# One line of pair steps for the second self attention and the second cross attention of a decoder kernel

## The edit

a1 and x1 become one line of sixteen items, `second_line`. `side` functions of every engine insert a1's post work and x1's query projection and split, per chunk, at fixed steps counted from a1's first (`second_base`). `post_a1` is `streamed` now: it uses the ring for its projection, bank 7 for its turns, and takes moments per chunk. `project_alone` projects the queries into bank 7. The output biases are added per chunk and signalled per chunk, x1's at step 50 + 16c. POOL's and SP's waits for x1's values and rows move into the items. The diff is cut; behind `second_base` its pieces are, in this order, the `side` functions of SP, PE (whole; the two lines, their waits and the "after" part are removed there), ACT, DVE and POOL.

```diff
+    def project_alone(self, pe, n):
+        g, nc, j = self.g, self.g.nc, self.jobs[n]
+        bank = g.line.bank7(pe, self.r1_ready.at(n + 1))
+        nc.tensor.matmul(bank[:, :], j["w"][0], j["src"], start=True, stop=True).then_inc(self.projected.sem, 1)
...
-        post_a1 = Post(g, "pa1", core_a1, g.w("a1_o"), bias=True)
+        post_a1 = Post(g, "pa1", core_a1, g.w("a1_o"), bias=True, streamed=True)
...
+        core_x1.values_ready = lambda pool, no: pool.wait_ge(*split_x1_keys.v_ready.at(NC))
+        core_x1.rows_written = lambda sp, no, n: n == "q" and split_x1.wait_job(sp, no // 2)
...
+        second_line = core_a1.items + core_x1.items
+        second_base = 8 * second_line[0].k
...
-            line.sync(sp, core_a1.items)
-            def first_loads():
-                line.first_loads(sp, core_x1.items)
-            split_x1.sync(sp, first_loads)
-            split_x1.wait_written(sp)
-            line.sync(sp, core_x1.items)
+            def side(step):
+                for c in range(NC):
+                    if step == second_base + 51 + 16 * c:
+                        split_x1.write(sp, c)
+            line.sync(sp, second_line, side)
...
+            def side(step):
+                for c in range(NC):
+                    at = step - second_base - 16 * c
+                    if at == 37:
+                        post_a1.turn(pe, c)
+                    if at == 39:
+                        post_a1.project(pe, c)
+                    if at == 45:
+                        post_a1.turn_x(pe, c)
+                    if at == 47:
+                        pe.wait_ge(*post_a1.xt_ready.at(c + 1))
+                        split_x1.project_alone(pe, c)
+                post_x1.run("tensor", pe, step)
+            line.tensor(pe, second_line, side)
...
+                    if at == 37:
+                        post_a1.copy(act, c)
+                    if at == 43:
+                        post_a1.norm(act, c)
+                    if at == 45:
+                        post_a1.copy_x(act, c)
+                    if at == 47:
+                        split_x1.first_part(act, c)
+                    if at == 49:
+                        split_x1.second_part(act, c)
...
+                    if at == 39:
+                        post_a1.add(dve, c)
+                    if at == 41:
+                        post_a1.take_moments(dve, c)
+                    if at == 47:
+                        split_x1.first_rest(dve, c)
...
+                    if at == 49:
+                        split_x1.third_part(pool, c)
+                    if at == 50:
+                        pool.wait_ge(*post_a1.xt_turned.at(c + 1))
+                        post_x1.add_bias(pool, g.row("x1_bo"), c)
```

More of the change, by code:

```diff
@@ L367, in source @@
         j = self.jobs[n]
-        return self.g.fbuf[n % 2][:, :] if j["kind"] == "rope" else j["src"]
+        return {"rope": self.g.fbuf[n % 2][:, :], "psum": self.g.bank[7][:, :], "sbuf": j["src"]}[j["kind"]]
     def first_part(self, act, n):
@@ L376, in first_part @@
             act.wait_ge(*self.rotated.at(n + 1))
+        if self.jobs[n]["kind"] == "psum":
+            act.wait_ge(*self.projected.at(n + 1))
         self.g.nc.scalar.copy(self.part(n, 0), self.source(n)).then_inc(self.s1_ready.sem, 1)
@@ L974, in run, with add_bias @@
             pass
-    def add_bias(self, pool, bias):
+    def add_bias(self, pool, bias, c):
         g, nc = self.g, self.g.nc
[L979 to L982, removed]
+        x = g.X[:, c * TC:(c + 1) * TC, :]
+        nc.gpsimd.tensor_tensor(x, x, bias.unsqueeze(1).to_broadcast([P, TC, D]), ALU.add).then_inc(self.biased.sem, 1)
     def turn(self, pe, c):
@@ L1017, in add @@
         g, nc = self.g, self.g.nc
-        if self.bias and c == 0:
-            dve.wait_ge(*self.biased.at(1))
+        if self.bias:
+            dve.wait_ge(*self.biased.at(c + 1))
         if self.w is not None:
@@ L2383, in _, with side @@
             gauss.scalar(act)
-            line.scalar(act, core_a1.items, lambda step: post_a1.run("scalar", act, step))
-            post_a1.run("scalar", act, "after", split_x1.scalar_steps(act))
-            line.scalar(act, core_x1.items, lambda step: post_x1.run("scalar", act, step))
+            def side(step):
+                for c in range(NC):
+                    at = step - second_base - 16 * c
+                    if at == 37:
[8 more added lines that the diff above has]
+                        split_x1.second_part(act, c)
+                post_x1.run("scalar", act, step)
+            line.scalar(act, second_line, side)
             post_x1.run("scalar", act, "after")
@@ L2440, in _, with side @@
             gauss.vector(dve)
-            line.vector(dve, core_a1.items, lambda step: post_a1.run("vector", dve, step))
-            post_a1.run("vector", dve, "after", split_x1.vector_steps(dve))
-            line.vector(dve, core_x1.items, lambda step: post_x1.run("vector", dve, step))
+            def side(step):
+                for c in range(NC):
+                    at = step - second_base - 16 * c
+                    if at == 39:
[4 more added lines that the diff above has]
+                        split_x1.first_rest(dve, c)
+                post_x1.run("vector", dve, step)
+            line.vector(dve, second_line, side)
             def steps():
@@ L2501, in _, with side @@
             pool.wait_ge(*depths.post.xt_turned.at(NC))
-            post_a1.add_bias(pool, g.row("a1_bo"))
+            for c in range(NC):
+                post_a1.add_bias(pool, g.row("a1_bo"), c)
             ready()
[L2504 to L2512, removed]
+            def side(step):
+                for c in range(NC):
+                    at = step - second_base - 16 * c
+                    if at == 49:
[3 more added lines that the diff above has]
+                        post_x1.add_bias(pool, g.row("x1_bo"), c)
+            line.gpsimd(pool, second_line, side)
             experts.scatter(pool, post_x1.normed)
```

## What the kernel has to compute

```python
x = _layernorm(x + _L0_attn_ref(x, Wq, Wk, Wv, Wo))            # a0: rotary self attention
x = _layernorm(x + _L0_xattn_ref(x, ctx, ctx))                 # x0: causal cross attention with alibi
x = _layernorm(x + _L0_ffn_ref(x, ...))                        # f0: 64 selected tokens get attention and an MLP
x = _layernorm(x + _L1_attn_ref(x, ...))                       # a1: self attention with a Gaussian bias
x = _layernorm(x + _L1_xattn_ref(ctx, ctx, x, mask, ...))      # x1: cross attention, queries from x
x = _layernorm(x + _L1_ffn_ref(x, ...))                        # mixture of 8 experts, 2 per token
```

```python
# a1, per head:  scores = q k^T / sqrt(8) + G;  ctx = softmax(scores) v;  out = ctx @ wo + bo
x = layernorm(x + out)
# x1, per head:
q = x @ Wq.T;  k, v = ctx_1024 @ Wk.T, ctx_1024 @ Wv.T
energy = where(mask == 0, -1e20, q k^T)
out = softmax(energy / sqrt(8)) v @ Wo.T + bo
```

## The kernel as it stood

| what | value |
|---|---|
| three runs | 1016.09, 1018.94, 1019.32 us; median 1018.94 |
| span of the profiled execution | 1016.3 us |
| mean granted PE clock | 0.839 |
| PE busy | 787.6 us (77%), 7086 instructions |
| DVE busy | 628.6 us (62%) |
| ACT busy | 508.2 us (50%) |
| POOL busy | 182.5 us (18%) |
| a1's last exponential starts at | 631.53 us |
| x1's first maxima start at | 667.45 us |

### Its profile

One profiled execution on the slowest core, in us unless ns is written; L12 is line 12 of the kernel. 1 busy time (PEld: TensorE's weight loads), 2 busy tenths in 40 slices (PEclk: granted clock), 3 DMA queues, 4 the chain that ended last, 5 costly groups with the idle time before them and its releaser, 6 DMA issues.

```text
span 1016.3 us, 20624 instructions
## 1 busy us (share of the span) xinstructions
PE 787.6 (77%) x7086; PEld 426.8 (42%) x7109; DVE 628.6 (62%) x2000; ACT 508.2 (50%) x867; POOL 182.5 (18%) x313
## 2 busy tenths in 40 slices
PE   2787898889996638866659999559999846999960
PEld 1232333444443414443413334313333435999950
DVE  2587987676755814246268994368887345555567
ACT  1157786556564312406417876506566524666630
POOL 2241211011110201001301110121000032602324
PEclk8698998999997765767658999659999957999985
DMA  5466541322120222001522210152110151212212
GB/s 131 114 203 177 155 119 49 115 64 64 51 81 1 63 63 50 2 1 47 140 63 71 73 35 2 37 132 68 51 49 3 57 216 40 90 48 60 75 46 66
DMA packets 76074, 75.57 MB, mean 74 GB/s; under 512 B 21376, under 2 KB 65152, under 8 KB 75216
## 3 DMA queue, kind: packets, MB, share of 16 engines
q1 hardware_dynamic: 73504, 67.18, 23.3%
q0 software_dynamic: 2480, 7.21, 2.1%
HBM read 50.66 MB, written 23.13 MB: 73 GB/s over the span
## 4 chain that ended last, share of the span: by engine, by line
PE 62%; DVE 18%; issue 6%; ACT 4%; POOL 4%; DMA 4%; SPq 2%; POOLq 0%; DVEq 0%; ACTq 0%
PE PS L648 12%; PE PS L582 12%; PE PS L1807 8%; PE PS L599 7%; DVE MS L753 5%; PE PS L662 4%; PE PS L1817 4%; PE PS L589 3%; PE PS L326 2%; POOL experts_x L1718 1%; PE PS L1012 1%; DVE Y L748 1%; DVE CX L770 1%; ACT X L1047 1%; PE PS L173 1%
## 5 line engine op out<-in xcount | busy, mean ns | idle before, releaser
L753 DVE TENSOR_REDUCE MS<-PS 128x2 f32<-128x512 f32 (+2 forms) x448 | 249.2, 591 | 122.1 <-PE PS L599 68.2
L711 ACT ACTIVATE BIG<-PS 128x1024 f32<-128x1024 f32 (+2 forms) x288 | 260.0, 907 | 85.5 <-PE PS L589 45.2
L582 PE MATMUL PS<-BIG 62*128 62x256 bf16 (+1 forms) x1088 | 205.9, 285 | 91.8 <-DVE MS L753 30.4
L589 PE MATMUL PS<-BIG 64*128 64x256 bf16 (+1 forms) x1088 | 187.1, 273 | 1.3 <-DMA BIG<-MT 1.3
L648 PE MATMUL PS<-BIG,VA 128*32 128x256 f32 (+1 forms) x2176 | 170.1, 386 | 1.8 <-ACT OT L704 1.8
L582 PEld LDWEIGHTS PS<-BIG 62*128 62x128 bf16 x1088 | 68.1, 96 | 235.6 <-issue 120.5
L704 ACT COPY OT<-PS 128x256 f32<-128x256 f32 (+1 forms) x144 | 51.9, 360 | 106.1 <-PE PS L648 106.1
L1807 PE MATMUL PS<-OT,VA 128*128 128x128 f32 x736 | 96.3, 278 | 0.4 <-ACT OT L1864 0.4
L1807 PEld LDWEIGHTS PS<-OT,VA 128*128 128x128 f32 x736 | 91.0, 195 | 0.7 <-ACT OT L1864 0.7
L817 POOL CAST MB<-MS 128x16 bf16<-128x16 f32 (+1 forms) x72 | 16.0, 222 | 383.0 <-DVE MS L753 191.8
L648 PEld LDWEIGHTS PS<-BIG,VA 128*32 128x32 f32 x2176 | 43.8, 110 | 73.6 <-issue 63.2
(11 more groups left out here) (223 smaller groups left out, 1091.8 us busy)
## 6 DMA issues: line engine op xcount, KB each, us to landing
rows_q<-parts SPq DMA_DIRECT2D x32, 192.0 KB, 2.1
rows_k<-parts SPq DMA_DIRECT2D x32, 192.0 KB, 2.1
BIG<-rows_q SPq DMA_DIRECT2D x64, 96.0 KB
BIG<-rows_k SPq DMA_DIRECT2D x64, 96.0 KB
BIG<-in_ex_w SPq DMA_DIRECT2D x3, 2048.0 KB, 11.8
BIG<-rows_q SPq DMA_DIRECT2D x64, 64.0 KB
BIG<-rows_k SPq DMA_DIRECT2D x64, 64.0 KB
OT<-experts_x SPq DMA_DIRECT2D x46, 64.0 KB
```

The source lines that it names most:

```text
L582: return nc.tensor.matmul(bank[:, first:first + kw], g.Q6[b.buf][rows, u, qt * P:(qt + 1) * P], g.K6[b.buf][rows, u, 0:kw], start=start, s ...
L589: return nc.tensor.matmul(g.bank[2 * (v % 2) + a][:, core.offset[kt]:core.offset[kt] + n], g.K6[b.buf][rows, v, kt * P:(kt + 1) * P], g.Q6 ...
L711: nc.scalar.activation(g.PT[v // 2 % 2][:, 2 * (v % 2):2 * (v % 2) + 2, 0:w], g.bank2[v % 2][:, :, 0:w], ACT.Exp, scale=SCALE).then_inc(se ...
L753: nc.vector.tensor_reduce(g.MS[:, 0:n, a, u], self.ring_bank["mx", step, a][:, 0:n * w] .rearrange("p (n k) -> p n k", n=n), axis=AX_X, op ...
```

## Forecast, written ahead of the run

PE was taken to set the cross attention's pace, PE and VectorE the self attention's; only the gap between them could go. 53.0 less 2.6 less 33.6 is 16.8 us off 1018.9: 1002 us, range 992 to 1012.

## Measured

The edit saved 1.3% of the run time.

| | us |
|---|---|
| before, median of the runs beside the change | 1018.68 (1016.09 to 1019.32) |
| after, median of 4 runs | 1006.75 (998.64 to 1011.6) |
| ratio, 95% interval | 0.9868 (0.9825 to 0.9911) |
| profiled execution of after | 998.64, its span 996.8, clock 0.853 |

A forecast was written before the change was run, and what follows sets the result against it.

The forecast's parts named there:

- Gap removed: Between self and cross attention, exponentials 63 to 74: eleven steps at 1.7 us replace 71.68 us, saving 53.0.
- fill given back: Cross attention's first steps, now full beside the self attention's values and contexts: 54 steps take 103.7 us, not 101.09; minus 2.6.
- Inserted work: Post work and query work at steps 37 + 16c and on: 8.4 us a chunk, four times 33.6.
- The parts agree: Check on the first line's chunk 3: PE 2.5 and VectorE 5.0 us add up to 7.5, against 7.2 measured.
- Sum: Whole kernel: 50.4 us gained less 33.6 for the chunks, 16.8 us off, giving 1002 us.
- low bound: The forecast's own fast end: steps at 1.66 us instead of 1.7 and 7.2 a chunk give 996 us.
- Rival 1: Clock falls behind addition, moments and remainder of each chunk; two more falls cost 3.0 us a chunk: 1014 us, chance 0.11.
- Rival 2: Each chunk's work runs in series across engines, 13.9 us a chunk, so slower: 1024 us, chance 0.05.
- Rival 3: Chunks use idle VectorE time in the cross attention, costing only about 5 us each: 989 us, chance 0.08.
- Rival 4: Late query rows make PE stand at step 112 or 64, losing some 16 us: 1018 us, chance 0.03.
- At nothing: Inserted ScalarE work (4.0 us a chunk), GpSimd's and SP's work, hidden in idle time and charged no cost.
- the sign of an error: Over steps 37 to 101, a mean PE clock below 0.85 would show the prediction wrong.

The follow-up runs named there:

- nothing_inserted: Changed kernel without the second self attention's post work and its query work (cross attention reads the first line's query rows): 970.9 us, ratio 0.9513 to the kernel before.
- pool_both: Changed kernel with statistics on VectorE at steps 40 and 41 and the moments' chain of small operations on GpSimd, in both lines: 986.01 us, ratio 0.967.
- before_again: The kernel before the change, unaltered, profiled in one more execution: 1015.78 us.
- no_query: Changed kernel without the second line's query projection, its split and its write; the cross attention reads the first layer's query rows: 1001.11 us.
- no_moments: Changed kernel without computing the moments in the four inserted chunks, one small operation giving the signal instead: 985.09 us, ratio 0.9656 to the kernel before.
- pool_late: As pool_both, with norm, turn of X and its copy one step later, and in the first line the split's first part: 989.36 us, ratio 0.9695.
- pool_chain: Changed kernel with statistics on VectorE at steps 40 and 41 and the moments' chain of small operations on GpSimd, second line only: 994.43 us, ratio 0.975.
- again: The changed kernel as it is, measured in five further rounds: 1005.92 us, ratio 0.9869 to the kernel before.

## Review

### Why the prediction was right, point by point

The forecast was 1002 us in 992 to 1012, faster with 0.89. It came out faster, at 1006, inside the range and 4 us above the forecast.

- *Gap removed, 53.0*, and *fill given back, 2.6*: net 50.4 forecast, 50.5 in nothing_inserted. The seam of nothing_inserted, 19.00, takes off 71.68 - 19.00 = 52.7; the 2.1 between this and 50.5 are the fill, a half microsecond less than forecast. A step of the seam took 1.73 us (1.7 forecast) with VectorE busy 17.74 of the 19.00 us and PE 17.04, so its pace lay near VectorE's floor and not at PE's 1.92, as assumed.
- *Inserted work, 8.4 a chunk*: 8.8. By parts: the moments 4.95, the query part 1.65 (forecast 0.9 for the projection, 0.3 for bank 7 and 0.69 for the remainder, 1.9), all else about 2.2. The four chunks, as blocks of after less blocks of nothing_inserted, cost 8.0, 8.8, 8.6 and 9.7. The query part came out 0.25 a chunk below its 1.9, the rest 0.6 above the 6.5 that the forecast leaves for it. A likely part of this is the fall of the clock that came along with the first line's 7.2: chunk 3 there had a short fall, and here two are short (3.4 us) and two long (6.8). The trace of before had a long one too, in chunk 1 of its first line:

```profile
157.00:163.00 6.00, 4.58 (x34) 1.25 (x34) 3.84 (x9) 2.35 (x5) 0.57 (x3) 0.50 0.32 86
```

  What a long fall costs more than a short one: 1.15 us by pool_both (2.49 less 1.34); 1.2 by chunk 3 of the first line, 35.22 us in before with a short fall and 36.45 in before_again with a long one; about 0.7 in this line, by the chunk costs of after less those of no_query (0.8, 2.3, 1.1, 2.3), whose falls are swapped. So with four short falls the line would be some 1.3 to 2.3 us shorter (an estimate), about the 1.5 by which the chunks exceed the forecast. All falls together are 2 x 1.34 + 2 x 2.49 = 7.7 of the 35.1 us by pool_both's prices (an estimate, rather high, since the long ones here begin earlier in the pause); the moments' 19.8 less the four pauses, 13.7 in sum, leave 6.1.
- *"The parts agree", 7.5 against 7.2*: this check of the prediction agreed by luck. Its parts hold no fall of the clock, which it says is inside the 7.2, and they assume that nothing overlaps. no_moments shows that something does: PE 2.5 + 0.9 and VectorE's 1.4 for addition and remainder are 4.8 a chunk, and 3.85 was paid. The two errors have opposite signs; the forecast rested on the measured block, so it did not suffer.
- *Sum*: 16.8 off forecast, 15.3 to 15.5 off in the line, in two executions of each kernel. The difference of 1.4 is the chunks' alone. (The forecast's low bound comes to 997 by its own terms, not 996.)
- *Median*: 12 to 13 us off. The intervals of the two ratios, 9 to 18 us, hold the line's 15.4. Outside the line the two executions of before differ by 2.3 us and those of after by 6.6 (span less line: 784.7 and 782.3 before, 780.6 and 787.2 after); the Gaussian stage at 24 or 30 us makes up 5.6 of the 6.6. Behind the line's last exponential both executions of after take 0.9 us more than those of before (212.6 and 213.1 against 211.7 and 212.2). Whether the remaining 2 to 3.5 us of the medians are the spread or a small real cost outside the line stays open.
- *Rival 1, the clock falls at three places of each chunk, 1014*: no. One fall a chunk, at the pause for the moments; at the pauses of 0.3 to 0.5 at the addition and in bank 7 there is none. The rule that the Trainium skill gives (TensorE: Matmul & The Clock Gate, "HAM oscillation — how this bites in real kernels") agrees with this trace as far as the long pauses go: each of the four is paid for anew. Its own case is a kernel with a long wait for DMA in every tile, so it does not speak for a pause of half a microsecond, and the prediction read more into it than it states.
- *Rival 2, all in series, 1024*: no wait of PE at the turn of X in the changed kernel, chunks far below 12.6. pool_late shows that such a wait exists a step away: 6.6 us in sum, in a line that took 5.4 us more than pool_chain's, two falls of the clock included.
- *Rival 3, the work finds idle time, 989*: no; without the moments it would have been near, with 3.85 a chunk. *Rival 4, the line does not close up*: no, the seam is 22.34 with its share of chunk 2 and without the 11 us wait of PE.
- *At nothing*: ScalarE's norm and copies and SP's and GpSimd's work were hidden, as said, but for one wait of PE of 0.5 us for rows of the maxima in after, which again does not have. A mean clock of 0.95, 0.90, 0.96, 0.92 over the four blocks is above the 0.85 named as the sign of an error.

What the prediction did not ask is whether a chunk has to cost this. More than half of its price is one operation group of VectorE that PE waits for, and cutting it up or moving it gave back 9.4 to 14.1 us of 35.

### What to carry to other kernels

A hole between two stages can be closed by running them as one line, and the saving can be read beforehand from the gap less the steps that will stand there; what has to stand between the steps then decides how much is kept. When two banks tie PE to VectorE, as here, what is put between VectorE's steps becomes a pause of PE (0.5 us at an addition, 3.7 at the moments), and a long one is paid a second time by the clock. So put such work in in pieces (here chunks whose pauses stayed at 1.1 us had no fall, and one of 1.6 was still followed by one), or give a chain of small operations to an idle engine, and look whether its consumer then waits.

### What the runs showed of the hardware

- Half-clock stretches within the second line lasted about 3.4 or about 6.8 us, at pauses of 1.60 to 3.74 us. Pauses of 2.9 to 3.7 us gave either length: short, long, short, long in both executions of after; long, short, long, short in no_query. In these three the long ones began 1.3 to 2.0 us before PE resumed, the short ones 0.5 to 0.9 after. Why is not shown.
- By pool_both a short one cost 1.34 us and a long one 2.49. An engine that is busy throughout would lose half of the time at half clock, 1.7 and, since 0.7 us of the long one lay in the pause, 3.1 (estimates); the prices are less.
- A pause does not always bring a fall: PE's waits of up to 2.4 us for ScalarE in pool_chain left the clock at 1.00, and a wait of 2.35 in pool_both, with the same code, was followed by one.
- One stage with the same instructions takes 24 or 30 us, PE busy 9.9 or 15.4 at a mean clock of 0.69 or 0.53, in both kernels and by no pattern that these runs show. Before judging a change of 1% by the median, it is worth comparing the stretch that it touches.
